# Delta-rule block kernel, FIR stage: column order in the early inversion steps, new places for block transfers, second half of v in eighths

## The diff under test

In the inversion, a step whose rows are narrower than there are rows below gives its operands with the column index innermost (`p j i`) instead of the row index order (`p i j`), and the product is laid out accordingly; the number of elements and of instructions is the same. The second half of v, eight transfers of 1 MB, is issued two before slab 0 and one after each of slabs 0 to 5, instead of all eight before slab 0. The store of inverted set 0 comes before slab 0; sets 1, 2 and 3 are stored after slabs 0, 1 and 2, sets 4 to 7 after slabs 5, 7, 9 and 11. Fetches of sets 3 to 8 come after slabs 0, 1, 2, 4, 6 and 8, where before they followed the stores after slabs 4, 5, 7, 9, 10 and 12.

```diff
--- before.py
+++ after.py
@@ -739,11 +739,11 @@
         INV_STEPS = 3 + 2 * (BLK - 1) + 1
         block = ctx.enter_context(nc.Block())
 
-        def load_v(eng, half):
+        def load_v(eng, half, pieces=range(8)):
 
             cols = slice(half * P, (half + 1) * P)
-            for i in range(0, NT, NT // 8):
-                tiles = slice(i, i + NT // 8)
+            for i in pieces:
+                tiles = slice(i * NT // 8, (i + 1) * NT // 8)
                 eng.dma_start(time_buf[:, tiles, cols], v_d[:, tiles, cols]).then_inc(v_in[half], 16)
 
         @block.sync
@@ -799,14 +799,16 @@
                 if j == BLK // 4 and between:
                     between()
                 below, width = BLK - 1 - j, j + 1
-                part = prod[:, 0:below * width].rearrange("p (i j) -> p i j", j=width)
+                factor = lower[:, j + 1:, j:j + 1].broadcast_to([P, below, width])
+                row = inv[:, j:j + 1, 0:width].broadcast_to([P, below, width])
+                rest = inv[:, j + 1:, 0:width]
+                if below > width:
+                    factor, row, rest = (ap.rearrange("p i j -> p j i") for ap in (factor, row, rest))
+                part = prod[:, 0:below * width].rearrange("p (i j) -> p i j", j=max(width, below))
                 eng.wait_ge(step, base + k)
-                eng.tensor_tensor(part, lower[:, j + 1:, j:j + 1].broadcast_to([P, below, width]),
-                                  inv[:, j:j + 1, 0:width].broadcast_to([P, below, width]), ALU.mult)\
-                    .then_inc(step, 1)
+                eng.tensor_tensor(part, factor, row, ALU.mult).then_inc(step, 1)
                 eng.wait_ge(step, base + k + 1)
-                eng.tensor_tensor(inv[:, j + 1:, 0:width], inv[:, j + 1:, 0:width], part, ALU.subtract)\
-                    .then_inc(step, 1)
+                eng.tensor_tensor(rest, rest, part, ALU.subtract).then_inc(step, 1)
                 k += 2
 
             eng.wait_ge(step, base + k)
@@ -889,17 +891,20 @@
             act.wait_ge(v_in[0], 16 * 8)
             gather(0)
             gather(1)
-            load_v(act, 1)
-            due = {2: 0, 4: 1, 5: 2, 7: 3, 9: 4, 10: 5, 12: 6, 14: 7}
+            keep(0)
+            load_v(act, 1, range(2))
+            kept = {0: 1, 1: 2, 2: 3, 5: 4, 7: 5, 9: 6, 11: 7}
+            fetched = {0: 3, 1: 4, 2: 5, 4: 6, 6: 7, 8: 8}
             for h in range(SLABS):
                 if h * CH == P - CH:
                     act.wait_ge(v_in[1], 16 * 8)
                 slab(h)
-                if h in due:
-                    s = due[h]
-                    keep(s)
-                    if 1 <= s <= ND - 3:
-                        fetch(s + 2)
+                if h < 6:
+                    load_v(act, 1, range(h + 2, h + 3))
+                if h in kept:
+                    keep(kept[h])
+                if h in fetched:
+                    fetch(fetched[h])
             keep(ND - 1)
             for u in range(3):
                 act.wait_ge(inv_out[u], 16 * (ND // 3))
```

## What the kernel has to compute

```python
inv = -(kb @ jnp.swapaxes(k, -1, -2)) * strict_lower
for i in range(1, chunk):
    inv = inv.at[..., i, :].add(jnp.einsum('...j,...jk->...k', inv[..., i, :], inv))
inv = inv + jnp.eye(chunk, dtype=q.dtype)
...
local_long = causal_dwconv(v_in, fir_long.reshape(-1, fir_long.shape[-1])).reshape(B, L, H, dv)
local_short = causal_dwconv(v_in, fir_short.reshape(-1, fir_short.shape[-1])).reshape(B, L, H, dv)
```

## Where the time went without the edit

| | |
|---|---|
| median time of 3 executions | 2725.15 us (2724.87 to 2726.97) |
| profiled execution, its own time | 2714.97 us |
| its span in the profile | 2713.3 us |
| TensorE busy | 2387.6 us (88%) |
| VectorE busy | 2143.5 us (79%) |
| ScalarE busy | 1525.7 us (56%) |
| GpSimd busy | 1775.9 us (65%) |

### Profiler output for the unedited kernel

One profiled execution on the slowest core, in us unless ns is written; L12 is line 12 of the kernel. 1 busy time (PEld: TensorE's weight loads), 2 busy tenths in 40 slices (PEclk: granted clock), 3 DMA queues, 4 the chain that ended last, 5 costly groups with the idle time before them and its releaser, 6 DMA issues.

```text
span 2713.3 us, 73659 instructions
## 1 busy us (share of the span) xinstructions
PE 2387.6 (88%) x22820; PEld 1786.5 (66%) x22820; DVE 2143.5 (79%) x5766; ACT 1525.7 (56%) x4005; POOL 1775.9 (65%) x1494
## 2 busy tenths in 40 slices
PE   4999999991487675999999999999999999999997
PEld 2555555551487664777777777777777777777775
DVE  5899999986948995677787778778778777777784
ACT  3878888881243242565555555555555565556552
POOL 2455555545888850477777777777777777777775
PEclk9999999995699887899999999999999999999996
DMA  9555555547999876234434433443444344434431
GB/s 337 196 181 179 196 201 186 184 166 223 258 285 276 226 212 172 66 88 110 95 94 105 110 93 94 106 108 94 92 110 104 97 93 110 101 95 98 110 88 39
DMA packets 643090, 391.99 MB, mean 144 GB/s; under 512 B 425209, under 2 KB 591810, under 8 KB 636866
## 3 DMA queue, kind: packets, MB, share of 16 engines
q1 hardware_dynamic: 613458, 332.03, 46.2%
q10 hardware_dynamic: 22704, 34.75, 3.8%
q0 software_dynamic: 6848, 24.24, 3.0%
HBM read 239.14 MB, written 151.78 MB: 144 GB/s over the span
## 4 chain that ended last, share of the span: by engine, by line
PE 50%; DVE 4%; issue 3%; ACT 2%; POOL 0%; SPq 0%; DVEq 0%; DMA 0%; POOLq 0%; ACTq 0%
PE rec_bank L1969 6%; PE rec_bank L1910 5%; PE rec_bank L2002 5%; PE rec_bank L2012 4%; PE rec_bank L2045 4%; PE rec_bank L1951 3%; PE rec_bank L1981 3%; PE rec_bank L2047 3%; PE rec_bank L2094 3%; PE rec_bank L2036 2%; PE rec_bank L1956 2%; PE rec_bank L1991 2%; ACT resid L1776 2%; PE rec_bank L1927 1%; PE rec_bank L1940 1%
## 5 line engine op out<-in xcount | busy, mean ns | idle before, releaser
L401 DVE SCALAR_TENSOR_TENSOR acc<-pre,taps,acc 128x512 f32<-128x512 f32 x576 | 396.9, 747 | 35.9 <-ACT acc L496 35.9
L603 PE MATMUL bank<-xnT,w_qkv 128*128 128x512 f32 x768 | 363.3, 610 | 12.4 <-ACT xnT L486 11.1
L921 PE MATMUL mix_bank<-chan,toep 128*128 128x128 f32 x1024 | 222.5, 301 | 160.0 <-ACT short L872 72.1
L1390 POOL TENSOR_TENSOR roots<-ssq,half_exp 128x24 f32<-128x24 f32 x64 | 277.6, 4338 | 20.7 <-DVE ssq L1511 20.7
L921 PEld LDWEIGHTS mix_bank<-chan,toep 128*128 128x128 f32 x1024 | 168.0, 206 | 166.9 <-issue 109.1
L1776 ACT ACTIVATE resid<-rec_bank 64x256 f32<-64x256 f32 x256 | 96.7, 378 | 318.9 <-PE rec_bank L1969 313.5
L323 POOL TENSOR_TENSOR sq<-qkvT 128x1024 f32<-128x1024 f32 x32 | 60.3, 1884 | 290.4 <-ACT qkvT L507 290.4
L603 PEld LDWEIGHTS bank<-xnT,w_qkv 128*128 128x128 f32 x768 | 137.3, 192 | 147.5 <-issue 122.6
L861 ACT ACTIVATE chan<-time_buf 128x512 f32<-128x512 f32 x64 | 70.6, 1107 | 272.5 <-PE mix_bank L922 134.7
L1370 POOL TENSOR_TENSOR mixed<-short,w_short 128x512 f32<-128x512 f32 x64 | 66.7, 1042 | 235.5 <-DVE w_short L1632 235.5
L922 PE MATMUL mix_bank<-chan,toep 128*72 128x112 f32 x1024 | 193.1, 272 | 0.0
(11 more groups left out here) (219 smaller groups left out, 6999.5 us busy)
## 6 DMA issues: line engine op xcount, KB each, us to landing
toep<-pad_d SPq DMA_DIRECT2D x256, 200.0 KB, 6.0
qkT_d<-qkvT SPq DMA_DIRECT2D x32, 1024.0 KB, 4.3
qkT<-qkT_d SPq DMA_DIRECT2D x64, 512.0 KB, 3.8
pad_d<-pad SPq DMA_DIRECT2D x2, 8448.0 KB, 40.4
xin<-in_x POOLq DMA_DIRECT2D x32, 512.0 KB, 4.4
xnT_d<-xnT SPq DMA_DIRECT2D x32, 512.0 KB, 3.6
v_d<-v_tok SPq DMA_DIRECT2D x32, 512.0 KB, 2.9
k_d<-k_tok SPq DMA_DIRECT2D x32, 512.0 KB, 3.7
```

Source lines behind the costliest of these rows:

```text
L401: dve.scalar_tensor_tensor(acc[u][:, m, :], pre[u][:, m, j:j + ST], taps[:, m, j:j + 1], acc[u][:, m, :], ALU.mult, ALU.add).then_inc(tap_ ...
L603: ins = pe.matmul(proj_bank[m % 2][:, :], w_qkv[:, c, m * P:(m + 1) * P], xnT[u][:, c, :], start=(c == 0), stop=(c == CD - 1))
L921: pe.matmul(sums, toep[t][:, c, kind, 0:P], chan[u][:, c, :], start=True, stop=True)
L1390: pool.tensor_tensor(roots[:, 0:3, :], ssq[:, 0:3, :], half_exp[:, 0:3, :], ALU.pow)\
```

## Forecast, written ahead of the run

The FIR stage ends when both ScalarE's slab chain and VectorE's chain have ended; slabs end about 0 to 15 us past the old end, plus up to 9 us for columns: plus 0 to 24, likeliest 10, so 2735 us, range 2703 to 2755.

## Measured

The kernel now needs 1.9% more time.

The changed kernel takes 2779.56 us (median of 4, 2777.09 to 2780.38); the kernel before takes 2726.06 us beside it (median of 4). The ratio is 1.0193, with a 95% interval of 1.0177 to 1.0209: slower by 53.5 us.

The account below looks back on a forecast made before the run.

Parts of the forecast that it names:

- The store of a set behind slabs 0, 1 and 2 makes ScalarE wait: ScalarE, FIR stage: it can't go on before sets 1, 2 and 3 are done, so three slabs are done at 825 us.
- Sets 1, 2 and 3 are done at 736, 780 and 825 us: VectorE's inversion, FIR stage: ready times of the early-stored sets, from 44.8 us a set as in the kernel before.
- The column order adds perhaps 3 us to a set, up to 9 us over three: VectorE's inversion steps: strided reads no faster, perhaps 3 us slower a set; up to 9 us more ahead of slab 3.
- Thirteen slabs at 17 to 18 us: ScalarE, FIR stage, after 825 us: the thirteen slabs left need 221 to 237 us.
- VectorE's late fetches cost 51.9 us, and that goes away: VectorE, FIR stage: new fetch places remove its idle time, so its chain ends some 25 to 45 us earlier.
- The 32.3 us of issue at the start go away: ScalarE, FIR stage: the 32.3 us it was held while issuing six pieces of v goes away.
- The way to a faster kernel: a set in 36 us: VectorE's inversion: column order shortens a set from 44.8 us, thirteen slabs end near 1020 us, giving 2697 to 2705 us.
- the slab chain: ScalarE's run of slabs in the FIR stage, forecast to end at 1046 to 1062 us before the column order's cost.

## Review

### Why the prediction was wrong

The prediction was 2735 us, range 2703 to 2755 us, with slower as the likeliest side. The kernel took 2779.56 us: the side was right, the size was not, and the time lies 25 us above the range.

The measured loss of 53.5 us has two causes of nearly equal size: the column order makes every inversion set slower, and the early stores make ScalarE stand still until a set is ready. Each was shown by undoing it alone. Putting the row order back in the changed kernel gave 2751.8 us, 27.8 us less. Putting the block transfers back at their old places gave 2756.8 us, 22.7 us less. With v in eighths as the only change the kernel took 2727.6 us against 2725.5 us, no difference that can be told.

Point by point:

- *The store of a set behind slabs 0, 1 and 2 makes ScalarE wait.* Right, and shown. The gathers behind them came after 33.9, 36.9 and 36.8 us of idle time. With the stores moved later, the last slab was stored at 1022 us instead of 1101 us and the kernel took 2748.2 us. With the row order put back and the stores still early the kernel took 2751.8 us; with the row order and the later stores together it took 2704.4 us, against 2724.9 us before. So the stores stood too early. Earlier fetches together with late stores gained 20.5 us on the kernel before; the fetches were moved a little along with the stores, and what each gave was not separated.
- *Sets 1, 2 and 3 are done at 736, 780 and 825 us.* Right for row order: the changed kernel with rows put back stored them at 734, 779 and 825 us. With the column order they came at 745, 795 and 846 us.
- *The column order adds perhaps 3 us to a set, up to 9 us over three.* Right in direction, but mis-sized, and too narrowly applied. A set grew by 4.7 us beside GpSimd, which worked in column order too (44.8 to 49.5 us over the first three), and by 3.8 us after GpSimd had finished (28.25 to 32.08 us). Slab 3 began 21 us later than with the row order (847.3 against 826.3 us), 2 us of it because VectorE's first set began that much later (646.4 against 644.5 us), and 19 us since four sets lie ahead of it, not three: sets 0 to 3. The same count of four was used for the base, but the column term was added for three only. Later stores also made ScalarE wait: 13.7 us behind slab 9 and 6.0 us behind slab 11.
- *Thirteen slabs at 17 to 18 us.* This term failed too. They took 253.7 us (847.3 to 1101.0 us), 19.5 us each, and 249.0 us with the row order, 19.2 us each; 221 to 237 us were taken. The pace was read from the last five slabs of the kernel before, and these follow a wait of 27.6 us: the first took 13.1 us (954.85 to 967.94 us) and all five 18.2 us on average, with another wait of 12.9 us among them. In the kernel with row order and late stores, where ScalarE waited for no set, the nine slabs after the last piece of v took 18.9 us each (852.98 to 1023.41 us), and TensorE waited 31.9 us in that stretch for weights still in transfer. So 17 to 18 us was too short for slabs without a wait before them; that weights pile up during a wait and make the next slab short fits this, but was not isolated. The slabs with pieces of v were slower still: slabs 3 to 5 took 20.3 us each with the row order (826.30 to 887.09 us), where one block transfer issued right behind a piece held ScalarE for 11.1 us. The waits for sets 6 and 7, which only the column order brings, come on top, but with them the thirteen slabs took only 4.7 us more (253.7 against 249.0 us).
- *VectorE's late fetches cost 51.9 us, and that goes away.* Of the 51.9 us, 11.1 us are the wait for the first set at the start of the stage, which the change does not touch; the late fetches cost 40.8 us. Of these 6.3 us are left, so the direction was right, but it gave nothing, because VectorE's chain did not end the stage: its last set was ready at 1070 us and the last slab was stored at 1101 us.
- *The 32.3 us of issue at the start go away.* True at slab 0, stored 24 us earlier. But with the eighths as the only change the next four slabs took 22.2 us each instead of 17.4 us, and nothing was left at the end. The DMA engines moved nearly as much in that stretch (690 to 830 us) as in the kernel before, 36.8 MB against 37.8 MB.
- *The way to a faster kernel: a set in 36 us.* It did not happen; a set took 49.5 us.

The waits were thus rightly seen, and two terms of the sum failed: the price of the column order ahead of slab 3 (up to 9 us; 19 us measured, 21 us with the later start of VectorE's first set) and the thirteen slabs (up to 237 us; 254 us measured). From the largest time of the slab chain that it allowed, 1062 us plus 9 us for the columns, to the 1101 us measured, 30 us are missing: 13 us, nearly all of it the column order, because slab 3 began at 847 us and not at 834 us (825 plus 9), and 17 us because the thirteen slabs took 254 us and not 237 us.

The 3 us for a set were what the trace of before gives. The closing multiply, which reads with a stride, took 2066 ns against 1427 ns for the opening one, 0.62 ns more for each of 1,024 elements; the 15 steps that change their order touch 5,200 elements in multiplies and subtractions together, which makes 3.2 us (an estimate). The term failed because a set grew by more than that and because it was counted for three sets only. The Trainium skill (SBUF — State Buffer, the note on cachelines under "Door 1: The DMA port swizzle") says that SBUF has 16-byte lines, that at least two accesses in a line are needed for full speed, and that each crossing to a new line is paid for. By that rule a walk down a column of 32 fp32 words pays on every element, and a row of two or more does not; the traces agree: 252 elements took 0.59 to 0.63 us by columns and 0.42 us by rows, and 60 elements took 0.25 us by columns and 0.22 us by rows, in rows of two as in rows of thirty.

### What to carry to other kernels

When a store is placed in the instruction stream of an engine that also feeds TensorE, work out when the thing to be stored is ready, and put the store behind that moment. A fetch wants to be early and a store late, and they need not stand together; here moving only the block transfers, with the row order and v in eighths in place, was worth 47.4 us (2751.8 to 2704.4 us). A loop order that leaves the number of elements alone can still change the price of each: read it from two instructions of the same trace that differ in little but their stride, and count every set that pays it. And a pace read from slabs that follow a long wait is too short for slabs that do not: here 18.2 us against 18.9 us and more.

### What the runs showed of the hardware

- A multiply or subtraction of two fp32 tensors on VectorE, both in SBUF, costs about 0.7 to 0.8 ns more for each element when it walks with a 128-byte stride (252 elements after GpSimd had finished: 0.42 against 0.59 and 0.63 us). That the subtraction writes with the stride too adds only 0.04 us to the 0.59 us of the multiply.
- A set on VectorE took 45.5 us while GpSimd did the same kind of work (set 1 of the kernel before, from the end of one closing multiply at 689.41 us to the next at 734.91 us) and 28.25 us after GpSimd had finished. Every size of step is longer beside GpSimd: in the first set of the kernel before, steps of 87 elements took 0.41 to 0.43 us on average and steps of 252 elements 0.61 to 0.70 us; in its last set, with GpSimd done, 0.25 and 0.42 us. No run here took GpSimd's work away, so this is seen and not isolated. The Trainium skill (SBUF — State Buffer, "Who interferes with whom") says that a VectorE instruction with two inputs in SBUF contends with a GpSimd instruction that reads SBUF; the traces agree with it, with 45.5 against 28.25 us.
- A block transfer issued on ScalarE's queue right behind a 1 MB piece of v held the engine for 5 to 14 us, where the same issue elsewhere took 0.3 to 2 us. In the kernel before, six pieces of v in a row held it for 32.3 us. That the queue was full at these times is a guess; no trace shows how full it was.
